# Projecting four token tiles at the end of attention, without transfers for the last context pieces

**Trace summary.** How to read it: one execution, slowest core, us unless ns; L and a number is a source line. 1 busy time by engine, 2 the same in 40 slices (tenths; PEclk the granted TensorE clock), 3 DMA queues, 4 the chain that set the end, 5 groups by cost and what they waited for, 6 DMA issues and landing times. The chain is left out here.

```text
span 1270.5 us, 17343 instructions
## 1 busy us (share of the span) xinstructions
PE 1212.8 (95%) x6120; PEld 754.9 (59%) x6120; DVE 742.8 (58%) x1367; ACT 536.7 (42%) x917; POOL 572.5 (45%) x431
## 2 busy tenths in 40 slices
PE   6988999999999999999978999999999999999996
PEld 3774555545555555554337888776656655667775
DVE  6647666666666666667756877752222232226986
ACT  3522555555555555556634544422221122222341
POOL 1133566666666666566740354462111111117771
PEclk8998999999999999999987999999999999999999
DMA  7624222233333332213234573519988789936540
GB/s 281 232 59 104 61 59 59 68 74 77 76 74 71 77 76 68 67 46 99 68 103 143 207 256 114 186 35 374 347 327 332 279 320 380 353 135 204 192 161 33
DMA packets 76125, 199.31 MB, mean 157 GB/s; under 512 B 22758, under 2 KB 31590, under 8 KB 71176
## 3 DMA queue, kind: packets, MB, share of 16 engines
q1 hardware_dynamic: 56216, 112.95, 29.3%
q0 software_dynamic: 19824, 85.26, 18.7%
HBM read 156.63 MB, written 41.16 MB: 156 GB/s over the span
## 5 line engine op out<-in xcount | busy, mean ns | idle before, releaser
L874 POOL TENSOR_TENSOR acc<-probs 128x1024 f32<-128x1024 f32 x126 | 298.5, 2390 | 189.2 <-PE ps_o L969 186.0
L1081 DVE TENSOR_REDUCE mx<-ps_s 128x1 f32<-128x512 f32 x497 | 309.0, 684 | 92.2 <-PE ps_s L919 90.7
L1057 ACT ACTIVATE probs<-ps_t 128x512 f32<-128x512 f32 x512 | 270.9, 599 | 143.9 <-PE ps_t L939 127.0
L919 PE MATMUL ps_s<-stack 96*128 96x512 f32 x497 | 206.6, 429 | 4.0 <-DVE part L1072 2.5
L939 PE MATMUL ps_t<-stack 98*128 98x512 f32 x512 | 206.8, 415 | 3.0 <-ACT probs L1057 3.0
L919 PEld LDWEIGHTS ps_s<-stack 96*128 96x128 f32 x497 | 91.9, 190 | 92.2 <-DVE mx L1081 53.5
L939 PEld LDWEIGHTS ps_t<-stack 98*128 98x128 f32 x512 | 96.4, 190 | 70.1 <-ACT probs L1057 41.6
L950 PE MATMUL ps_o<-probs,v_all 128*32 128x512 f32 x1024 | 136.3, 605 | 0.0
L2187 DVE TENSOR_TENSOR gu<-sil,ps_up 128x512 f32<-128x512 f32 x44 | 30.1, 685 | 128.0 <-PE ps_up L1678 105.0
L1545 POOL DMA_INDIRECT xe_d<-h,slot_i x64 | 71.8, 1122 | 60.3 <-DVE slot_i L2020 43.0
L1886 ACT ACTIVATE gu_h<-gu 128x512 fp32r<-128x512 f32 x44 | 27.8, 631 | 149.6 <-DVE gu L2187 149.6
(11 more groups left out here) (281 smaller groups left out, 1962.6 us busy)
## 6 DMA issues: line engine op xcount, KB each, us to landing
e_gu<-in_wgu POOLq DMA_DIRECT2D x15, 2816.0 KB, 10.5
ws_raw<-in_wsh SPq DMA_DIRECT2D x35, 768.0 KB, 6.2
stack<-part SPq DMA_DIRECT2D x176, 128.0 KB, 2.3
e_da<-in_wd_a POOLq DMA_DIRECT2D x16, 1024.0 KB, 6.7
e_db<-in_wd_b POOLq DMA_DIRECT2D x16, 384.0 KB, 8.1
x_sb<-in_x SPq DMA_DIRECT2D x16, 256.0 KB, 4.4
wm<-in_wmod SPq DMA_DIRECT2D x4, 1024.0 KB, 7.3
xe_d<-zero SPq DMA_DIRECT2D x16, 256.0 KB, 8.9
```

Of the source, the lines that this page charges most:

```text
L874: eng.tensor_tensor(acc[:, hd, :], old, new, ALU.add).then_inc(s_add[hd], 1)
L919: eng.matmul(bank(what), stack[u % SLOTS3][0:STACK, hd, qt * P:(qt + 1) * P], stack[u % SLOTS3][0:STACK, 2 + hd, cc * HALF:(cc + 1) * HALF ...
L1057: eng.activation(probs[:, (QT * u + kt) % RING, hd, cc * HALF:(cc + 1) * HALF], ps_t[tile % BANKS][:], ACT.Exp, scale=SCALE).then_inc(s_ex, 1)
L1081: eng.tensor_reduce(mx[:, u % 2, at, cc:cc + 1], bank(("S", u, m)), AX.X, ALU.max)\
```

**Starting point.**

| | us |
|---|---|
| median of three runs | 1274.79 |
| lowest, highest | 1271.25, 1275.56 |
| the profiled execution's time | 1272.59 |
| its span | 1270.5 |
| TensorE busy | 1212.8 (95%) |
| VectorE busy | 742.8 (58%) |
| ScalarE busy | 536.7 (42%) |
| GpSimd busy | 572.5 (45%) |

**Task.**

```python
h = _layernorm(x) * (1 + ca) + sa
# attention, heads of 32
attn = jax.nn.softmax(jnp.einsum('gqd,gkd->gqk', q, k) * norm, axis=-1)
ctx = jnp.einsum('gqk,gkd->gqd', attn, v)
x = x + ga * (ctx @ Wproj.T + bproj)
h = _layernorm(x) * (1 + cb) + sb
x = x + gb * ffn(h)     # router, 32 experts of capacity 64, shared expert
```

**Change tried.**

- Lead-in: each projection of pairs 1 and 2 is cut in two pieces of six matmuls, three score tiles apart; VectorE reads it five tiles after it, not four. The second half of pair 2's projection moves to behind the first transposed scores of pair 0.
- End of attention: the context of tiles 2 and 3 is loaded and split ahead, into buffers of its own. TensorE does the first three blocks of tiles 0 and 1 ahead of the last weighted values and sums, those of tiles 2 and 3 behind them, and the last block and the bias of all four in the attention block. The last two pairs' pieces are written by ScalarE and VectorE into the context tiles. The second program begins with the transposes.
- End of the kernel: all four last additions of result rows are VectorE's, not two GpSimd's.

```diff
-    LEAD_P = {4: ("P", 1, 0), 11: ("P", 1, 1), 24: ("P", 2, 0)}
-    LEAD_READ = 4
+    LEAD_P = {3: ("P", 1, 0), 10: ("P", 1, 1), 23: ("P", 2, 0)}
+    LEAD_REST = 3
+    LEAD_READ = 5
...
             for m in range(TILES):
                 score(0, m)
                 if m in LEAD_P:
-                    proj(*LEAD_P[m][1:])
+                    proj(*LEAD_P[m][1:], blocks=range(KT // 2))
+                if m - LEAD_REST in LEAD_P:
+                    proj(*LEAD_P[m - LEAD_REST][1:], blocks=range(KT // 2, KT))
...
-            proj(2, 1)
             eng.wait_ge(s_init, SLOTS3)
...
+                    if u == 0 and kt == 0:
+                        proj(2, 1)
...
-            weighted(PAIRS - 1, QT - 1)
-            for n, step in enumerate(SUMS_AT):
-                if step >= QT:
-                    sums(PAIRS - 1, n)
+            def first_blocks(r):
+                h, low = ((ct_h, ct_l), (c1_h, c1_l))[r // 2]
+                for k in range(KT - 1):
+                    for m, (a, w) in enumerate(((h, wp_h), (h, wp_l), (low, wp_h))):
+                        eng.matmul(late[f"ps_acc{r}"][:], a[:, r % 2, k, :], w[:, k, :],
+                                   start=(k == 0 and m == 0), stop=False)
+
+            def last_block(r):
+                h, low = ((ct_h, ct_l), (c1_h, c1_l))[r // 2]
+                for a, w in ((h, wp_h), (h, wp_l), (low, wp_h)):
+                    eng.matmul(late[f"ps_acc{r}"][:], a[:, r % 2, KT - 1, :], w[:, KT - 1, :], start=False, stop=False)
+                eng.matmul(late[f"ps_acc{r}"][:], sel[:, 0], bp[:], start=False, stop=True).then_inc(s_py, 1)
...
             for r in range(2):
+                first_blocks(r)
+            weighted(PAIRS - 1, QT - 1)
+            for n, step in enumerate(SUMS_AT):
+                if step >= QT:
+                    sums(PAIRS - 1, n)
+            eng.wait_ge(s_pre, 3)
+            for r in range(2, 4):
+                first_blocks(r)
+            for i in range(2):
+                eng.wait_ge(s_ctl, 2 * (i + 1))
+                for r in range(2 * i, 2 * i + 2):
+                    last_block(r)
...
+            eng.activation(c1_h[:, :, 0:KT - 1], ct[:, :, 0:KT - 1], ACT.Copy).then_inc(s_hi1, 1)
+            eng.wait_ge(s_cn, PAIRS - 1)
+            here = slice(2 * HN, 3 * HN)
+            eng.activation(ct[here, :, KT - 1], cnorm[0:HN, 0:2 * P].rearrange("p (r n) -> p r n", r=2), ACT.Copy)\
+                .then_inc(s_c14, 1)
+            eng.activation(ck1[here], cnorm[0:HN, 2 * P:4 * P].rearrange("p (r n) -> p r n", r=2), ACT.Copy)\
+                .then_inc(s_c14, 1)
...
+            for half, cols in enumerate(halves):
+                dst = (ct[3 * HN:4 * HN, :, KT - 1], ck1[3 * HN:4 * HN])[half]
                 eng.reciprocal(rsum[:, cols], ps_o[:, 1, cols]).then_inc(s_rs, 1)
                 eng.wait_ge(s_rs, PAIRS + half)
+                eng.tensor_tensor(dst, ps_o[0:HN, 0, cols].rearrange("p (r n) -> p r n", r=2),
+                                  rsum[0:HN, cols].rearrange("p (r n) -> p r n", r=2), ALU.mult).then_inc(s_c15, 1)
...
-            for r in range(2):
-                project_rest(r)
-            for r in range(2):
-                project(1, r)
...
-            for q in (0, 2):
-                eng.wait_ge(s_half, q + 1)
-                eng.tensor_tensor(res[:, q], res[:, q], last[q], ALU.add).then_inc(s_last, 1)
...
-                    if q % 2 == 1:
-                        eng.wait_ge(s_half, q + 1)
-                        eng.tensor_tensor(res[:, q], res[:, q], last[q], ALU.add).then_inc(s_res, 1)
+                    eng.wait_ge(s_half, q + 1)
+                    eng.tensor_tensor(res[:, q], res[:, q], last[q], ALU.add).then_inc(s_res, 1)
```

More of the change, by code:

```diff
@@ L81, in adaln_kernel @@
                  ("ctx_stored", "ct_loaded0", "ct_loaded1", "x1_loaded0", "x1_loaded1", "cb_sb_loaded",
-                  "router_loaded")}
+                  "router_loaded", "ctx_high", "ctx_low", "projected")}
         prologue_and_attention(nc, x, wqk, wv, wproj, bproj, wr_se, c, wmod, mod_rows, sum_d, inv_d, ctx_t, xe_d,
@@ L140, in reserve @@
         mid("slot_i", [P, H2_ROWS, 2, TOPK], U32)
+        mid("ck1", [P, 2, P])
         def keep(name, shape, dt=F32):
@@ L159, in reserve @@
         after.close()
+    with ExitStack() as over:
+        take(over, "ahead_of_h2", [P, 2 * KT * D + 3 * 2 * KT * P + 2 * D])
+        take(over, "c1_h", [P, 2, KT, P], F32R)
+        take(over, "c1_l", [P, 2, KT, P], F32R)
     with ExitStack() as experts:
@@ L622, in attention @@
             lead.append(LEAD_P[m - LEAD_READ])
-    tail = [("S", 1, 0), ("S", 1, 1), ("M", 0, 0)] + [("S", 1, m) for m in range(2, AHEAD)] + [("P", 2, 1)]
+    tail = [("S", 1, 0), ("S", 1, 1), ("M", 0, 0)] + [("S", 1, m) for m in range(2, AHEAD)]
     order = [("P", 0, 0), ("P", 0, 1)] + lead + tail
@@ L628, in attention @@
             order += [("S", w, m) for w, m in pre]
+            if u == 0 and kt == 0:
+                order.append(("P", 2, 1))
             if kt in PROJ_AT and u + 3 < PAIRS:
@@ L703, in attention @@
         s_pre = sem("first_ct_split")
+        s_hi1 = sem("second_ct_high")
+        s_c14 = sem("ctx14_placed")
+        s_c15 = sem("ctx15_placed")
+        s_cth, s_ctl, s_py = ready["ctx_high"], ready["ctx_low"], ready["projected"]
         s_ct = [ready["ct_loaded0"], ready["ct_loaded1"]]
@@ L709, in attention @@
         ct, ct_h, ct_l, x1, h2 = late["ct"], late["ct_h"], late["ct_l"], late["x1"], late["h2"]
+        ck1, c1_h, c1_l = late["ck1"], late["c1_h"], late["c1_l"]
         ga = h2[:, 2]
@@ L770, in store_ctx @@
                                   cnorm[HN * g:HN * (g + 1), :]).then_inc(s_cst, 16)
-            def first_ct(u):
-                for r in range(2):
-                    eng.dma_start(ct[HN * (u % 4):HN * (u % 4 + 1), r, KT - 1], cnorm[0:HN, r * P:(r + 1) * P])\
-                        .then_inc(s_ct[r], 16)
             def load_late():
@@ L839, in _ @@
                             .then_inc(s_ct[r], 16)
-            eng.wait_ge(s_cn, PAIRS - 1)
-            first_ct(PAIRS - 2)
+                        eng.dma_start(ck1[0:2 * HN, r], ctx_v[0:2 * HN, KT - 1, (2 + r) * P:(3 + r) * P])\
+                            .then_inc(s_ct[r], 16)
+                    eng.wait_ge(s_pre, 2)
+                    for r in range(2):
+                        eng.dma_start(ct[:, r, 0:KT - 1], ctx_v[:, 0:KT - 1, (2 + r) * P:(3 + r) * P])\
+                            .then_inc(s_ct[r], 16)
             store_ctx(PAIRS - 2)
-            eng.wait_ge(s_cn, PAIRS)
-            first_ct(PAIRS - 1)
             eng.wait_ge(s_wp, 16)
@@ L898, in _, with proj @@
         def _(eng):
-            def proj(u, half):
+            def proj(u, half, blocks=range(KT)):
                 what = ("P", u, half)
-                ge(eng, s_ws, u)
-                ge(eng, s_used, freed[what])
+                if blocks[0] == 0:
+                    ge(eng, s_ws, u)
+                    ge(eng, s_used, freed[what])
                 at = (u // NI) * S + half * HALF
-                for k in range(KT):
+                for k in blocks:
                     for m, (w, a) in enumerate(((wqk_h, hth), (wqk_l, hth), (wqk_h, htl))):
@@ L907, in proj @@
                                         start=(k == 0 and m == 0), stop=(k == KT - 1 and m == 2))
-                mm.then_inc(s_proj, 1)
+                if blocks[-1] == KT - 1:
+                    mm.then_inc(s_proj, 1)
             def score(u, m):
@@ L1041, in copy_sums @@
                 eng.activation(o_sb[:, 1], ps_o[:, 1], ACT.Copy).then_inc(s_os, 1)
-            for u in (1, 2):
-                for half in range(2):
-                    high_part(u, half)
+            for u, half in ((1, 0), (1, 1), (2, 0)):
+                high_part(u, half)
             for u in range(PAIRS):
@@ L1062, in _ @@
                         copy_sums(u - 1)
+                    if u == 0 and kt == 0:
+                        high_part(2, 1)
                     if kt in PROJ_AT and u + 3 < PAIRS:
                         high_part(u + 3, PROJ_AT.index(kt))
+            for r in range(2):
+                eng.wait_ge(s_ct[r], 64)
+            eng.activation(c1_h[:, :, 0:KT - 1], ct[:, :, 0:KT - 1], ACT.Copy).then_inc(s_hi1, 1)
[5 more added lines that the diff above has]
+                .then_inc(s_c14, 1)
+            eng.wait_ge(s_c14, 1)
+            eng.wait_ge(s_c15, 1)
+            eng.activation(ct_h[:, :, KT - 1], ct[:, :, KT - 1], ACT.Copy).then_inc(s_cth, 2)
+            eng.wait_ge(s_c14, 2)
+            eng.wait_ge(s_c15, 2)
+            eng.activation(c1_h[:, :, KT - 1], ck1[:], ACT.Copy).then_inc(s_cth, 2)
         @block.vector
@@ L1167, in _ @@
                 maximum(1, m)
-            low_part(2, 1)
             for u in range(PAIRS):
@@ L1182, in _ @@
                         split_first_ct()
+                    if u == 0 and kt == 0:
+                        low_part(2, 1)
```

(46 more changed lines are left out.)

**Predicted.** The prediction took VectorE's row maxima to set the lead-in's pace and VectorE's chain the way to gate-up. It summed 4 + 2 - 0.4 = 5.6 us, from 1274.8 to about 1269.3 us, range 1263.5 to 1275.5.

**Effect.** The edit hardly moved the run time (-0.31%).

The kernel took 1269.72 us after the change (median of 17 executions, 1265.08 to 1273.57) against 1273.99 us before (17 executions, 1269.91 to 1279.63). The ratio is 0.9969, with a 95% interval of 0.9957 to 0.9982: about 4 us faster, between 2.3 and 5.5 us.

The account below looks back on a forecast made before the run.

Parts of the forecast that it names:

- The prediction's step for the last additions: Kernel's end: two additions leave GpSimd, VectorE does four in series at some 0.7 us each; about 0.4 us lost.
- The lead-in, 4 us forecast: Lead-in up to the transposed scores: halved projections and moving pair 2's last projection together save 4 us.
- projections in halved pieces: Lead-in: 12-matmul projections in one piece starve VectorE's row maxima; halving them should close about 3 us of gaps.
- The second step: Lead-in: pair 2's last projection behind the first key tile starts transposed scores about 7 us earlier, once maxima are loaded.
- what the prediction had for half clock: Behind the first key tile: the moved projection's matmuls come back there, 2.7 us, or 5.2 us at half clock.
- The prediction's own rival: Lead-in: the moved projection runs at half clock and takes the lead-in's gain; part of the slower case, chance 0.09.
- Attention's end, 2 us forecast: From attention's end to gate-up: gate-up starts at about 682 or 683 us instead of 684.64, about 2 us saved.
- The first blocks ahead of the last sums: Attention's end: 4.4 us of blocks go first, so the reciprocal starts 2 us later and residuals 3.3 us later.
- The late load of the shared weights: Before gate-up: first shared weights, issued later, may hold ScalarE's copies; gate-up then at 683 us, not 682.
- the prediction's strongest way to slower: Moved projection at half clock takes lead-in's gain; TensorE, idle after 664, keeps half clock into gate-up: near 1279 us, slower 0.09.

**Why the prediction was right, and where it was wrong.**

The prediction gave 1269.3 us (5.6 us faster; 1274.8 less 5.6 is 1269.2), and 1269.72 us was measured (4 us faster than the 1273.99 us of 17 executions before, where the prediction counted from a median of three). That the time came out so near was luck, since two large errors met: it counted 4 us saved in the lead-in, 2 us at attention's end, and 0.4 us lost at the last additions. Run by themselves, the three parts gave 0.4, 1.5 and 2.9 us saved, of which only the last is clear of the noise.

- **The main cause: the kernel no longer ends with GpSimd's drain.** The prediction's step for the last additions (two leave GpSimd, VectorE does four in series, 0.4 us lost) took the last addition for the end of the kernel, as the chain of waits shows it. Before, GpSimd's drain at the block's end took 7.67 us from 1262.6 us on and ended 3.5 us behind SyncE's last branch, to which SyncE comes when its stores have landed. With the last additions alone moved to VectorE the kernel took 1270.86 us against 1274.29 us (ratio 0.9977, 0.9958 to 0.9996). With one GpSimd clear of 128x2 elements added behind them, which slows no addition, it took 1274.81 us (ratio 1.0009, 0.9993 to 1.0025). Taking the drain off the end is thus worth most of the 4 us measured: 2.9 us, net of what the additions in series cost. After the change GpSimd's drain was over at 1248.9 us, 23 us ahead of the end. The cost that the prediction did see is real and well sized: SyncE's branch came 0.3 us later behind the last matmul.
- **Rejected: quicker additions as the cause.** An addition of VectorE takes 0.69 us without GpSimd's beside it and 1.23 us with it. The Trainium skill (SBUF — State Buffer, section "SBUF: two separate sides") says that VectorE with two inputs from SBUF and a GpSimd instruction that reads SBUF take turns at a shared pair of ports; the trace agrees, with 1.23 us against 0.69 us. But with the late clear on GpSimd each addition took 0.69 us too, and the time was that of before.
- **The lead-in, 4 us forecast: wrong.** It had two steps. The first was that projections in halved pieces close about 3 us of VectorE's gaps ahead of its row maxima. With the pieces cut alone, VectorE's gaps fell from 3.7 to 3.1 us only, and the kernel took 1273.15 us against 1274.03 us (ratio 0.9993, 0.9976 to 1.0009). TensorE still waits three times, 1.7 to 2.4 us (2.24 us each before), for the bank of TensorE's output memory that VectorE's low part of a projection frees. The second step was that the transposed scores start about 7 us earlier once the last projection is moved behind them. With the move alone they started 1.35 us earlier, with cut and move 2.6 us. In all three profiles with the move they start 4.6 us behind the last row maximum of pair 0, as the maxima's way through memory comes behind it (2.5 us from the end of their copy at 114.15 us to the scores at 116.68 us in the profile of after). Before, that maximum ended 25.2 us after the first score tile and the scores began at 34.0 us, so by this estimate 4.2 us were the most to be had; and the maxima ended 1.7 us (cut and move) and 2.9 us (move alone) later than that. The price was near what the prediction had for half clock (5.2 us), about 5 us: from the first transposed scores to the third key tile's exponentials it took 12.9 to 13.2 us with the move and 8.0 us without it. The kernel with the move alone was 3.4 us slower (ratio 1.0027, 1.0013 to 1.0041). The prediction's own rival, that the move at half clock takes the lead-in's gain, is what came true there. Cut and move together gave 1274.37 us against 1274.29 us (ratio 0.9997, 0.9982 to 1.0013). That they cost less than the move alone is measured; in the profiles the transposed scores start 1.2 us sooner with both, and why the timed difference is larger is not shown.
- **Attention's end, 2 us forecast: right in mechanism, about 1.5 us in size, not quite clear of nothing.** The first blocks ahead of the last sums did push the reciprocal back (7.4 us behind the last exponential, 4.9 us before), and the residual came later (16.66 us against 12.75 us). The shorter way from there to the first gate matmul paid for it: 18.6 us against 23.6 us. The whole stage fell from a mean of 36.2 us in six profiles (34.9 to 36.9 us) to 34.6 us in two (34.0 and 35.2 us), and the kernel with this part alone took 1271.51 us against 1274.29 us (ratio 0.9988, 0.9973 to 1.0002). The late load of the shared weights did hold ScalarE, as the prediction allowed: it stood 11.88 us for them, and the copies of the transposed rows began only behind that split, 1.4 us after their first transposes had ended. Half clock did last into the shared expert's products, as the prediction's strongest way to slower has it, for 6.2 us after the change; but it was 2.9 us with this part alone, and 3.5 to 4.9 us in the six profiles with attention's end as before, so no loss can be read from that.
- **What is left open.** In the two profiles with the whole new lead-in the third key tile starts 2.9 us later than in the four with the lead-in as before (44.61 us against a mean of 41.73 us), yet the timed runs with the lead-in alone put its cost at no more than 1.7 us. A profile is one execution, both of these were slower than their kernel's median, and the granted clock in this stretch differs: between 92 and 96 us it was 0.57 with cut and move and 1.00 with the cut alone.

**What to carry to other kernels.**

Look at the drains at the end of the last block, not only at the last busy instruction: an engine whose drain is long must get its last instruction early, and a short tail instruction given to GpSimd can set the end of the whole kernel. Before moving TensorE work behind a start that it seems to delay, ask what else holds that start, and at what clock the moved work will run where it comes to lie. And when a sum of several changes comes out as forecast, time the parts alone: here the total agreed within 0.5 us while its largest term, 4 us, measured 0.4 us, and its smallest, 0.4 us lost, measured 2.9 us saved.

**What the runs showed of the hardware.**

GpSimd's drain ended 6.3 to 6.4 us behind its last instruction in the last block of every kernel read for it: 1270.3 against 1263.95 us in before, 1248.9 against 1242.59 us in after, 1268.3 against 1261.90 us with the clear of 0.10 us. It was the same behind an addition, a gather and a clear, and in before more than 20 us after the gathers. At the end of the attention block in before it was 0.7 us (649.1 against 648.40 us). What the drain waits for in the last block, where GpSimd issues 128 indirect transfers, was not tried. The length that a drain is shown with says less than its end: GpSimd's of 7.67 us in before begins at 1262.64 us, ahead of the addition of 1262.69 to 1263.95 us that it waits for. Read in the same way, by their ends, the other engines' drains in the last block of after come at most 0.05 us behind their last instruction: 1261.69 against 1261.66 us on ScalarE, 1269.25 against 1269.20 us on VectorE and 1265.57 against 1265.52 us on TensorE, with lengths of 0.66, 0.73 and 3.0 us.
